# Attention scores from float32r high and low parts laid block-diagonally on 128 rows, biases added by matmul, relu in one pass, and the last query block in halves

### What does this kernel compute?

```python
def layer(h, p):
    q = (h @ wq.T + bq_).reshape(bh, sl, H, DH)
    k = (h @ wk.T + bk_).reshape(bh, sl, H, DH)
    scores = jnp.einsum('blhd,bmhd->bhlm', q, k) * inv_sqrt_d
    w_avg = jax.nn.softmax(scores, axis=-1).mean(axis=1)
    new_w = jax.nn.softmax(CSCALE * w_avg + rel[None], axis=-1)
    sa = jnp.einsum('blm,bme->ble', new_w, h)
    h1 = _ln(h + sa, l1w, l1b)
    h2 = _ln(h1, l2w, l2b)
    ff = jax.nn.relu(h2 @ w1.T + b1_) @ w2.T + b2_
    return (_ln(h2 + ff, l3w, l3b), None)
```

### What was edited?

- Keys and queries are held in two parts, high and low, in float32r; the four products of parts give 32 rows a head, four heads fill 128 rows. The projection weights come with each column repeated four times, so the projection itself writes 512 columns (4 head groups) instead of 128. Rounding a masked copy and subtracting it leaves the high part on some rows and the low part on the others.
- The queries are block-diagonal over the four heads (`qd`), put there by four DMAs a block; a score tile is one matmul of 128 x 128 by 512. The matmuls of `lay_keys` and the three-way splits are gone.
- The biases of queries, keys and the first feed-forward product are added by a matmul into the same bank; relu then is one pass over 512 columns (two of 256 for the last block).
- For the last block of each layer, the second softmax, its transposes and its product with the distance factors go in two halves, and so do the keys of the next layer. The splits of the query blocks 1 to 3 move behind the start of the next layer (`LATE`).
- The lags in `STEPS` are set anew, and start-up loads other constants.

```diff
-TERMS = ((0, 0), (0, 1), (1, 0), (0, 2), (1, 1), (2, 0))
-NTERM = len(TERMS)
-ROWS = DH * NTERM
-C_B1, C_W2, C_B2, C_BQ, C_BK = 0, CH, CH + 1, CH + 2, CH + 3
-NCOL = CH + 4
+PARTS_OF_KEY, PARTS_OF_QUERY = (0, 0, 1, 1), (0, 1, 0, 1)
+NTERM = len(PARTS_OF_KEY)
+assert HG * NTERM * DH == P
+C_W2, C_B2, NCOL = range(3)
+MASK_Q, MASK_K, MASK_B = range(3)
...
+LATE = {"query_top": (2.5, 12.5, 26.5), "query_rest": (4.5, 14.5, 28.5)}
...
-        def score_operands(stack, i):
-            qb.append(stack.enter_context(nc.sbuf_tensor(f"qb{i}", [2 * ROWS, 2, PAIRS, S], bf16)))
-            kb.append(stack.enter_context(nc.sbuf_tensor(f"kb{i}", [2 * ROWS, PAIRS, S], bf16)))
...
+            qd = scoring.enter_context(nc.sbuf_tensor("qd", [P, NT, NG, HG, P], f32r))
...
+        def sides(i, left, whole):
+            if i < LAST:
+                return ((0, NT, whole, m0),)
+            return (0, NT // 2, left, m0), (NT // 2, NT, whole, sc[NS - 1])
...
-                for n, (part, _) in sorted(enumerate(TERMS), key=lambda z: z[1][0]):
-                    sp.wait_ge(q_part, 4 * (u * NT + i) + PART_DONE[part])
-                    for hh in range(2):
-                        r = ROWS * hh + DH * n
-                        sp.dma_start(qb[u % 2][r:r + DH, hh, :, tokens(i)], qp[P // 2 * hh:P // 2 * hh + P // 2, i, part, :]) \
-                            .then_inc(q_loaded[i], 16)
+                if u == 0:
+                    sp.wait_ge(zeroed[i], 1)
+                sp.wait_ge(ql_ready, u * NT + i + 1)
+                for h in range(HG):
+                    rows_of = slice(h * QS, h * QS + QS)
+                    sp.dma_start(qd[rows_of, i, :, h, :].bitcast(f32), ql[rows_of, i % 2, :, :].bitcast(f32)).then_inc(q_loaded[i], 16)
...
+            def query_top(u, i):
                 b = u * NT + i
                 gp.wait_ge(qf_ready, b + 1)
-                wait_later(gp, q_loaded[i], u * 2 * NTERM * 16)
-                for n in range(4):
-                    split(qf[:, i, :], qp[:, i, :, :], n, q_part, 4 * b)
-            def split_keys(u, i):
-                gp.wait_ge(kf_ready, u * NT + i + 1)
-                wait_later(gp, lay_put, 2 * ((u - 1) * NT + i + 1))
-                for n in range(4):
-                    split(kf[:, i, :], kp[:, i, :, :], n, k_part[0], 4 * (FAST * (u - 1) + i))
+                wait_later(gp, ql_ready, b)
+                nc.gpsimd.tensor_scalar(qtop[:, :, :], qf[:, i, :, :], mask[:, MASK_Q:MASK_Q + 1], 0.0, ALU.mult, ALU.add).then_inc(qtop_ready, 1)
+            def query_rest(u, i):
+                b = u * NT + i
+                gp.wait_ge(qtop_ready, b + 1)
+                if b >= 2:
+                    gp.wait_ge(q_loaded[(i - 2) % NT], ((b - 2) // NT + 1) * HG * 16)
+                nc.gpsimd.tensor_tensor(ql[:, i % 2, :, :], qf[:, i, :, :], qtop[:, :, :].bitcast(f32), ALU.subtract).then_inc(ql_ready, 1)
+            def key_top(u, i):
+                gp.wait_ge(kf_ready, keys_laid(u, i)[1])
+                nc.gpsimd.tensor_scalar(ktop[:, :, :], kf[:, :, :], mask[:, MASK_K:MASK_K + 1], 0.0, ALU.mult, ALU.add).then_inc(ktop_ready[0], 1)
+            def key_rest(u, i):
+                gp.wait_ge(ktop_ready[0], keys_laid(u, i)[1])
+                wait_later(gp, scores_ready, (u - 1) * TILES)
+                nc.gpsimd.tensor_tensor(kb[u % 2][:, :, tokens(i)], kf[:, :, :], ktop[:, :, :].bitcast(f32), ALU.subtract).then_inc(kb_ready[0], 1)
...
-                full, parts = kf[:, i, :], kp[:, i, :, :]
-                nc.vector.tensor_copy(parts[:, 0, :], full).then_inc(done, 1)
-                dve.wait_ge(done, before + 1)
-                nc.vector.tensor_tensor(full, full, parts[:, 0, :], ALU.subtract).then_inc(done, 1)
-                dve.wait_ge(done, before + 2)
-                nc.vector.tensor_copy(parts[:, 1, :], full).then_inc(done, 1)
-                dve.wait_ge(done, before + 3)
-                nc.vector.tensor_tensor(parts[:, 2, :], full, parts[:, 1, :], ALU.subtract).then_inc(done, 1)
...
+            def key_rest(u, i, half, first, end):
+                bank = psum[banks_of(u, i)[KEYS + half]]
+                dve.wait_ge(ktop_ready[1], keys_laid(u, i, half)[1])
                 wait_later(dve, scores_ready, (u - 1) * TILES)
-                nc.vector.tensor_copy(kb[u % 2][:, PAIRS // 2:PAIRS, tokens(i)],
-                                      psum[banks_of(u, i)[3]][0:2 * ROWS, :].rearrange("r (a s) -> r a s", s=P)).then_inc(lay_high_ready[1], 1)
+                nc.vector.tensor_tensor(kb[u % 2][:, first:end, tokens(i)], bank[:, first * P:end * P].rearrange("p (g s) -> p g s", s=P),
+                                        kfast[:, i % 2, first:end, :].bitcast(f32), ALU.subtract).then_inc(kb_ready[1], 1)
...
+                for (first, end, done, bank), (_, _, turned, _) in zip(sides(i, left_pt, pt_ready), sides(i, left_ewt, ewt_ready)):
+                    dve.wait_ge(turned, t + 1 if turned is left_ewt else b + 1)
+                    nc.vector.tensor_tensor(pt[:, b % 2, first:end, :].rearrange("p c (q n) -> p c n q", n=4),
+                                            bank[:, first * P:end * P].rearrange("p (c n q) -> p c n q", c=end - first, n=4),
+                                            g_sb[:, i, first:end, :].rearrange("p c (q n) -> p c n q", n=4), ALU.mult).then_inc(done, 1)
...
-                        for c in range(CH // 2, CH):
-                            nc.vector.tensor_scalar(relu[:, b % 2, c, :], psum[banks_of(t + 1, i)[0]][:, tokens(c - CH // 2)],
-                                                    col[:, t, C_B1 + c:C_B1 + c + 1], 0.0, ALU.add, ALU.max).then_inc(relu_high[1], 1)
+                        nc.vector.tensor_scalar(relu[:, b % 2, CH // 2:CH, :].rearrange("p c s -> p (c s)"), psum[banks_of(t + 1, i)[WORK]][:, 0:F // 2],
+                                                0.0, 0.0, ALU.max, ALU.add).then_inc(relu_high, 1)
...
+            def keys_out(u, i):
+                act.wait_ge(k_ready, keys_done(u, i))
+                wait_later(act, kb_ready[0], keys_laid(u, i)[1] - 1)
+                nc.scalar.activation(kf[:, :, :].rearrange("p g s -> p (g s)"), psum[banks_of(u, i)[KEYS]][:, :], ACT.Copy).then_inc(kf_ready, 1)
+            def keys_top(u, i, half, first, end):
+                act.wait_ge(k_ready, keys_done(u, i, half))
+                if u == 0 and i >= 2:
+                    act.wait_ge(kb_ready[1], i - 1)
+                nc.scalar.activation(kfast[:, i % 2, first:end, :].rearrange("p g s -> p (g s)"),
+                                     psum[banks_of(u, i)[KEYS + half]][:, first * P:end * P], ACT.Copy,
+                                     scale=mask[:, MASK_K:MASK_K + 1]).then_inc(ktop_ready[1], 1)
+            def queries_out(u, i):
+                b = u * NT + i
+                act.wait_ge(q_ready, b + 1)
+                wait_later(act, ql_ready, b - NT + 1)
+                nc.scalar.activation(qf[:, i, :, :].rearrange("p g s -> p (g s)"), psum[banks_of(u, i)[QUERIES]][:, :], ACT.Copy).then_inc(qf_ready, 1)
...
+                        for first, end, done, _ in sides(i, left_ew, ew_ready):
+                            nc.scalar.activation(ew[:, b % 2, first * P:end * P], mean[:, first * P:end * P], ACT.Exp).then_inc(done, 1)
...
+            def add_bias(u, a, bank, first, end):
+                bank_read(bank)
+                nc.tensor.matmul(psum[bank][:, 0:(end - first) * P] if a == OF_UP else psum[bank][:, first * P:end * P],
+                                 bias_halves[:, u % 2, a, :], bsel_sb[:, first:end, :], start=True, stop=False)
+            def project(u, i, a, bank, first, end):
+                for g in range(first, end):
+                    ins = quarters(psum[bank][:, g * P:g * P + P], wqk_sb[:, u % 2, a, g, :], h3t[:, i, :], False, g == end - 1)
+                return ins
...
-                for part in range(3):
-                    pe.wait_ge(*k_parts(u, i, PART_DONE[part]))
-                    for first, bank, (read, count) in halves:
-                        if part == 0:
-                            bank_read(bank)
-                        for pair in range(PAIRS // 2):
-                            ins = nc.tensor.matmul(psum[bank][0:2 * ROWS, tokens(pair)], lay_sb[:, part, first + pair, :], kp[:, i, part, :],
-                                                   start=(part == 0 and pair == 0), stop=(part == 2 and pair == PAIRS // 2 - 1))
...
-                for h in range(HG):
-                    q0 = i * P + n * QS
-                    ins = nc.tensor.matmul(sc[s % NS][h * QS:h * QS + QS, :], qb[t % 2][:, h % 2, 2 * g + h // 2, q0:q0 + QS],
-                                           kb[t % 2][:, 2 * g + h // 2, :], start=True, stop=True)
-                ins.then_inc(scores_ready, 1)
+                queries_n = qd[:, i, g, :, :].rearrange("p h (q n) -> p n (h q)", n=4)[:, n, :]
```

(168 more changed lines are left out.)

336 lines of the change are left out of this document (160 added, 176 removed), and 16 rows, old and new, of the table STEPS.

### Where does the old version spend its time?

One profiled execution on the slowest core, in us unless ns is written; L12 is line 12 of the kernel. 1 busy time (PEld: TensorE's weight loads), 2 busy tenths in 40 slices (PEclk: granted clock), 3 DMA queues, 4 the chain that ended last, 5 costly groups with the idle time before them and its releaser, 6 DMA issues.

```text
span 517.8 us, 15725 instructions; the slowest of 8 cores (510.1 to 517.8 us)
## 1 busy us (share of the span) xinstructions
PE 426.2 (82%) x6077; PEld 232.9 (45%) x6077; DVE 388.9 (75%) x1059; ACT 370.4 (72%) x1042; POOL 215.4 (42%) x481
## 2 busy tenths in 40 slices
PE   2987897798997788897788896888997888877986
PEld 1722454522455523454423454523455423436886
DVE  4798984489984499974589984599964689987542
ACT  2498993389994399984499994499974499975341
POOL 4543456323466332556332555313555364533100
PEclk9999999779999899989979999899999889999999
DMA  7365000130000121000120000130000120000000
GB/s 184 126 197 113 9 11 13 27 86 10 3 8 13 27 63 37 1 13 9 25 72 28 3 13 11 27 89 6 4 16 9 27 97 2 1 3 2 2 11 10
DMA packets 26570, 18.23 MB, mean 35 GB/s; under 512 B 21760, under 2 KB 23168, under 8 KB 25984
## 3 DMA queue, kind: packets, MB, share of 16 engines
q1 hardware_dynamic: 26496, 17.23, 12.3%
HBM read 12.24 MB, written 0.26 MB: 24 GB/s over the span
## 4 chain that ended last, share of the span: by engine, by line
ACT 27%; PE 27%; DVE 18%; issue 13%; POOL 8%; SPq 5%; DMA 2%; POOLq 0%; DVEq 0%; ACTq 0%
ACT ex L817 22%; DVE negmax L590 7%; PE sc L972 6%; PE mean L990 4%; PE m L881 4%; POOL rstd L390 4%; SPq L344 3%; PE sc L918 2%; PE sc L1029 2%; PE mean L952 2%; DVE bn L528 2%; PE m L1029 2%; DMA ex<-lay 2%; ACT ew L829 1%; PE m L1057 1%
## 5 line engine op out<-in xcount | busy, mean ns | idle before, releaser
L817 ACT ACTIVATE ex<-sc,negmax 128x512 f32<-128x512 f32 x384 | 262.4, 723 | 23.8 <-DVE negmax L590 21.4
L590 DVE TENSOR_REDUCE negmax<-sc 128x1 f32<-128x512 f32 x384 | 247.1, 678 | 19.5 <-PE sc L972 16.8
L972 PE MATMUL sc<-kb,qb 96*32 96x512 bf16 x1536 | 147.2, 404 | 37.0 <-ACT ex L817 28.8
L972 PEld LDWEIGHTS sc<-kb,qb 96*32 96x32 bf16 x1536 | 40.8, 95 | 142.8 <-ACT ex L817 112.7
L990 PE MATMUL mean<-ex,rw 128*32 128x512 f32 x768 | 101.6, 609 | 2.2 <-DVE rw L601 1.8
L439 POOL TENSOR_TENSOR rw<-sel_sb,zinv 128x128 f32<-128x128 f32 x90 | 35.9, 399 | 139.0 <-DVE zinv L595 139.0
L817 ACT ACTIVATION_READ_ACCUMULATOR ex<-sc,negmax 128x1 f32 x384 | 92.3, 240 | 0.0
L390 POOL TENSOR_TENSOR rstd<-veps,nhalf 128x1 f32<-128x1 f32 x80 | 44.3, 555 | 93.7 <-DVE veps L537 93.7
L918 PE MATMUL m<-kp,lay_sb 128*96 128x128 bf16 x408 | 28.0, 226 | 2.2 <-DVE r L722 2.2
L990 PEld LDWEIGHTS mean<-ex,rw 128*32 128x32 f32 x768 | 22.2, 111 | 15.7 <-DVE rw L601 5.4
L918 PEld LDWEIGHTS m<-kp,lay_sb 128*96 128x96 bf16 x408 | 25.8, 127 | 4.8 <-DVE r L722 2.9
(11 more groups left out here) (160 smaller groups left out, 662.9 us busy)
## 6 DMA issues: line engine op xcount, KB each, us to landing
qb<-qp SPq DMA_DIRECT2D x288, 16.0 KB
row<-rows SPq DMA_DIRECT2D x6, 448.0 KB, 5.5
fh_raw<-fh SPq DMA_DIRECT2D x2, 1024.0 KB, 6.5
w_sb<-w1t SPq DMA_DIRECT2D x6, 256.0 KB, 3.6
w_sb<-w2t SPq DMA_DIRECT2D x6, 256.0 KB, 4.0
ex<-lay SPq DMA_DIRECT2D x1, 1152.0 KB, 8.0
g_sb<-gmat SPq DMA_DIRECT2D x1, 1024.0 KB, 12.4
wqk_sb<-wqk SPq DMA_DIRECT2D x1, 640.0 KB, 5.8
```

The source lines that it names most:

```text
L590: nc.vector.tensor_reduce(negmax[:, s % RT:s % RT + 1], sc[s % NS][:, :], AX, ALU.max, negate=True).then_inc(max_ready, 1)
L817: nc.scalar.activation(ex[:, s % ET, :], sc[s % NS][:, :], ACT.Exp, bias=negmax[:, c:c + 1], accum_out=zsum[:, c:c + 1]).then_inc(exp_read ...
L972: ins = nc.tensor.matmul(sc[s % NS][h * QS:h * QS + QS, :], qb[t % 2][:, h % 2, 2 * g + h // 2, q0:q0 + QS], kb[t % 2][:, 2 * g + h // 2, ...
```

### How long did it take before?

| what | value |
|---|---|
| time, median of 3 | 526.09 us |
| the profiled execution: slowest core (7) | span 517.8 us |
| spans of the 8 cores | 510.1 to 517.8 us |
| PE busy | 426.2 us (82%) |
| VectorE (DVE) busy | 388.9 us (75%) |
| ScalarE (ACT) busy | 370.4 us (72%) |
| GpSimd (POOL) busy | 215.4 us (42%) |
| exp of the score tiles (384) | 723 ns each |
| maximum of the score tiles (384) | 678 ns each |
| score matmuls (1536, four a tile) | 404 ns each |
| mean granted TensorE clock, core 7 | 0.960 |

### Faster or slower?

Slower: a run takes 10.6% more time than it did.

The changed kernel takes 579.11 us (median of 5 runs) against 526.77 us, 52 us more, where 496 us were forecast. The ratio is 1.106, with a 95% interval of 1.101 to 1.110: slower by 10.6%. The ratios, unlike the medians, leave out runs in which the cores of one die ran longer at a lower granted clock. The profiled execution spans 577.4 us (core 3), before 517.8 us (core 7).

The account below looks back on a forecast made before the run. ScalarE was taken to set the pace while tiles run, a chain of waits behind the last tile. Savings of 11 us, 20 us and a 2 us first-layer stall made 33, less 3 for GpSimd passes: 496 us, range 483 to 512.

Parts of the forecast that it names:

- The tile gets no slower, and TensorE no bound: Score tiles: a float32r matmul of 512 columns takes about 0.24 us, shows as about 0.40 like the four bf16 matmuls.
- the 11 us expected from that: While tiles run: less ScalarE work, limited by nearly full VectorE, saves 1.8 us a layer, 11 us over six.
- 20 us less over five boundaries: Between layers: quicker keys plus halves and relu shorten the chain through the last block, 20 us over five boundaries.
- 3.3 from the keys: Layer end: half copy and subtraction, about 0.9 us, replace split, 24 layings and copy, 4.2 us: 3.3 us less.
- 0.8 from halves and relu: Layer end: work in halves and the changed relu give another 0.8 us a boundary.
- a risk that the forecast had named: 512-wide GpSimd passes, wider projections or lower clock delay the chain 5 us a layer: about 525 us; within 2% 0.09.
- Start-up: 0: Start of the kernel: one large load is swapped for another and for work on GpSimd, with no change in time.

### Why was the prediction wrong?

The forecast was 496 us, 30 us faster; the measured time is 579.11 us, 52 us slower. In the profiles, which span 59.6 us more, the six stretches with tiles took 30 us more, the five boundaries between layers 14, the start 8 and the closing net 7.

**The main cause** is the order in which the changed kernel takes its queries. A tile's 128 weight columns lie four elements apart, which slows its weight load on a TensorE that is now the full engine, and the product with the distance factors has to undo the order. With the queries of a tile side by side and the plain product, and nothing else changed, the kernel takes 542.82 us: 36 of the 52 us. The weight load of a tile falls from 314 to 188 ns, the product of a block from 1.12 to 0.68 us. By the profiles 14.5 us of the gain are in the stretches, where the plain product alone changed nothing, so they belong to the weights. Another 21 us are in the boundaries, and some 17 of these (an estimate, at the 3.7 us that a boundary of the changed kernel took more on cores where the clock fell than on those where it stayed) are the granted clock, which now stayed at 1.00. Other edits brought the gain in the boundaries too, as told below.

**"The tile gets no slower, and TensorE no bound" failed.** The forecast priced the tile by how closely float32r matmuls of 256 columns follow each other in the closing net, 0.12 us, and took 0.24 us for 512. The moving side bears that out: a score tile started 0.23 us behind the one before where they came closest, in 36 of 182 pairs. The strided weights were left out, and so was the wait for a free bank, which comes ahead of the whole load: the most frequent step was 0.46 us, and it is 0.34 us with the queries side by side. The busy time of a tile rose from 0.38 to 0.50 us, where it was forecast to stay. The Trainium skill ("TensorE: Matmul & The Clock Gate", LDWEIGHTS) gives a load as columns / 1.2 ns; an estimate by it is 107 ns for 128 columns. The profile shows 188 ns side by side and 314 ns strided, and these decide.

**The TensorE work that the change adds was never summed.** The forecast counted what ScalarE and VectorE lose and treated TensorE, busy 7.09 of 8 us, as no bound. It went from 46.1 busy us in a stretch of 52 to 56.2 in one of 57.6: 7.4 us more from the score tiles, 1.7 from the bias matmuls and 1.5 from the projection in four copies, less 1.1 for the layings that are gone. In the last layer, which projects nothing, the stretch is 54.8 us and not 57.6. With three of four projections left out the kernel takes 557.27 us. ScalarE did lose its work, 370.4 to 357.9 us, but it no longer set the pace, so the 11 us expected from that were not there. With the queries side by side and three of four projections left out a stretch is still 53.8 us against 52.1 (538.24 us in all); TensorE's score tiles then take 26.4 us of it against 24.0 and the bias matmuls 1.7 us, and what of these costs the time stays open.

**"20 us less over five boundaries" failed, and turned into 14 us more.** That was about 4 us a boundary: 3.3 from the keys, 0.8 from halves and relu. The keys' part was half right: from the last block's key copy to the first tile it is 1.8 us, but the 4.2 us that the forecast started from stood in a boundary whose clock had fallen, and at full clock it was 3.4 us. So it gained 1.6 us, and the whole boundary, with the clock at 1.00 in both, only 0.5 us (23.9 against 24.4); what took the rest was not told apart. On top came a risk that the forecast had named, with 5 us a layer, and then priced at 3 us in all: 512-wide GpSimd passes in the way, and a lower clock. Here the pass did not delay GpSimd's powers but VectorE, 0.35 us of work stretched to 1.28 us, and in 30 of the 40 boundaries of the eight cores TensorE's granted clock fell to 0.50 for 10.2 us, with the last block's products on the chain. That costs 3.7 us a boundary. With that subtraction in four pieces the kernel takes 559.81 us, a boundary 23.4 us, and the clock never stays low for so long. With only the product with the distance factors made plain it takes 564.37 us, and there too the clock stayed up for longer. So the 36 us above and these gains are in part the same microseconds, and side by side together with the pieces was not measured. The Trainium skill ("SBUF — State Buffer", Who interferes with whom) says that GpSimd shares a pair of ports with a VectorE instruction in a two-port mode, that the first to issue holds the pair for its whole instruction, and that the other fully blocks. The trace agrees in that the scaling started 0.07 us behind the subtraction and ended only behind it, but by 0.08 us, less than the 0.35 us that it takes alone. Why the clock falls in one boundary and not in another is not settled: with the same pause of 1.7 us ahead of the last block's transpose it fell on one core and stayed on another.

**"Start-up: 0" failed by 8 us.** The weights land at 11.84 us and GpSimd prepares biases and weights behind them; only at 14.62 us does it come to the powers of the first norms, where it was at 7.24. So the first projection starts 7.2 us later, and the first row maximum is at 32.1 us and not 24.3. This is read from the trace; no run moved that work. With one of four groups projected the first maximum is at 29.1 us.

**The closing net was not in the sum** and takes 7 us more (63.5 against 56.2 us). 6.6 us of them lie ahead of the first product with a 512 x 512 square, beside the tail of the last layer's last block: it starts 22.5 us behind the last row maximum and not 15.9. The clock is part of it (0.70 on average in that piece against 1.00), but with the queries side by side, where it was 0.84, the piece still takes 20.8 us; the rest stays open.

### What carries over to other kernels?

Before a change moves work onto an engine, sum that engine's new busy time for the stretch in question, weight loads and all: here TensorE's 7.09 of 8 us left 0.91 us of room in 8, and its busy time in a stretch grew by 22%. A weight operand with a stride is to be priced from a row with that stride; it cost 126 ns a load, 384 times, and the order in which data is laid once a block is the cheap place to pay for it. In a stretch that is one chain of waits, a long pass of GpSimd beside a short one of VectorE cost 0.93 us here, and the fall of the clock that went with it 3.7 us, so such a pass is cut into pieces or put elsewhere. Two pieces of a chain are compared at the same granted clock: the 4.2 us that the forecast set out to save were 3.4 at full clock. And work given to an engine at the start is checked against what stands behind it in that engine's queue.

### What did the runs show of the hardware?

- A float32r weight load of 128 x 128 took 188 ns with the columns side by side and 314 ns with a stride of four elements.
- The product of 128 x 512 on VectorE took 0.68 us plain and 1.12 us with its operands permuted at the same stride.
- One VectorE scaling of 128 x 128 took 0.35 us alone, 1.28 us beside a GpSimd subtraction of 1.27 us, and 0.47 us beside the same subtraction in four pieces.
- In one execution of one kernel, boundaries with 10.2 us at a granted clock of 0.50 took 27.6 us (30 of 40), those at 1.00 throughout 23.9 us (three of 40), with the same pause of TensorE, 1.7 us, in either kind.
- A pause of TensorE shortened from 1.71 to 0.90 us took 4.4 us off a boundary, and a chain shortened by 0.44 us took 3.2 us off: the granted clock was then at 0.50 for 3.4 us or not at all, where it had been for 10.2 us.
